# Expert tiles of two halves, and eight of four quarters, in a fused Mamba and mixture-of-experts layer

**Profiler page.** The page is one execution under the profiler, slowest core; times in us unless marked ns, Lnnn a source line. Parts: engine busy times, 40 slices in busy tenths (PEclk is TensorE's granted clock), DMA queues, the critical chain, the costliest instruction groups (busy, mean ns, idle before and its releaser), DMA issues.

```text
span 580.8 us, 10376 instructions
## 1 busy us (share of the span) xinstructions
PE 527.4 (91%) x3207; PEld 338.7 (58%) x3207; DVE 441.5 (76%) x889; ACT 368.8 (63%) x683; POOL 369.5 (64%) x273
## 2 busy tenths in 40 slices
PE   6998987899899899998997989999999999999982
PEld 6655564577577567576893445555555454555761
DVE  6888978999999999795973547776776666666375
ACT  3779976988888677336435656666666665666121
POOL 1937699999999996200013557776777667776243
PEclk9999998999999999997998989999999999999998
DMA  7039100000000000796374842332334533333293
GB/s 225 2 115 437 78 1 1 1 1 1 1 1 2 0 1 1 267 395 227 126 279 170 271 149 90 110 98 89 101 123 140 156 103 117 104 99 88 97 412 145
DMA packets 23150, 70.00 MB, mean 121 GB/s; under 512 B 5639, under 2 KB 9525, under 8 KB 22584
## 3 DMA queue, kind: packets, MB, share of 16 engines
q1 hardware_dynamic: 13224, 43.35, 20.7%
q0 software_dynamic: 7680, 21.51, 12.1%
q10 hardware_dynamic: 2192, 4.46, 2.0%
HBM read 56.85 MB, written 14.55 MB: 123 GB/s over the span
## 4 chain that ended last, share of the span: by engine, by line
PE 24%; POOL 21%; DVE 18%; issue 18%; DMA 9%; ACT 9%; DVEq 0%; POOLq 0%; SPq 0%; ACTq 0%
POOL dbu L1306 10%; DVE hs L1508 7%; PE ps L878 6%; PE ps L901 5%; DMA xg<-token_rows,gidx 4%; POOL xg L1359 4%; PE ps L735 3%; DMA expert_rows<-yb,sidx 3%; POOL expert_rows L1366 2%; DVE hs L1514 2%; ACT hct L1078 2%; DVE cacc L1453 2%; PE ps L936 2%; PE ps L891 2%; PE ps L785 2%
## 5 line engine op out<-in xcount | busy, mean ns | idle before, releaser
L1306 POOL TENSOR_TENSOR dbu<-dtu,bbc 128x1024 f32<-128x1024 f32 x63 | 147.5, 2369 | 15.8 <-DMA bbc<-b_scratch 12.9
L1508 DVE TENSOR_TENSOR_SCAN hs<-ps,dbu 128x1024 f32<-128x1024 f32 x64 | 143.7, 2276 | 11.7 <-issue 4.8
L1359 POOL DMA_INDIRECT xg<-token_rows,gidx x80 | 78.8, 985 | 91.3 <-DVE gidx L1751 60.0
L1214 ACT COPY second<-wexp 128x1216 f32 x80 | 96.5, 1206 | 59.1 <-PE ps L901 53.3
L1366 POOL DMA_INDIRECT expert_rows<-yb,sidx x80 | 81.2, 1015 | 51.3 <-issue 27.5
L878 PE MATMUL ps<-wexp,xt 128*64 x320 | 110.1, 466 | 1.8 <-ACT xt L1200 1.2
L878 PE MATMUL ps<-second,xt 128*64 128x352 f32 x320 | 110.2, 467 | 0.0
L901 PE MATMUL ps<-wexp,hT 88*64 x320 | 86.4, 393 | 0.0
L901 PE MATMUL ps<-second,hT 88*64 88x256 f32 x320 | 86.4, 393 | 0.0
L1078 ACT ACTIVATE hct<-ps,token_c 128x128 f32<-128x128 f32 x248 | 67.5, 385 | 21.3 <-PE ps L647 21.1
L1069 ACT ACTIVATE ps<-dt,a_sb 128x1020 f32<-128x1020 f32 x64 | 71.7, 1145 | 12.1 <-DVE hs L1508 12.0
(11 more groups left out here) (216 smaller groups left out, 856.3 us busy)
## 6 DMA issues: line engine op xcount, KB each, us to landing
wexp<-w_exp SPq DMA_DIRECT2D x32, 608.0 KB, 9.0
bbc<-b_scratch SPq DMA_DIRECT2D x1, 4096.0 KB, 17.3
yall<-expert_rows SPq DMA_DIRECT2D x8, 512.0 KB, 12.0
yall<-expert_rows ACTq DMA_DIRECT2D x8, 512.0 KB, 12.7
bbc<-b_scratch SPq DMA_DIRECT2D x1, 2048.0 KB, 14.0
bbc<-b_scratch SPq DMA_DIRECT2D x1, 1536.0 KB, 8.2
shared_hidden<-sg SPq DMA_DIRECT2D x1, 1536.0 KB, 6.6
h_back<-shared_hidden SPq DMA_DIRECT2D x6, 256.0 KB, 2.7
```

What stands on the lines that cost most here:

```text
L1214: nc.scalar.copy(second[:, j % WBUF, :], wexp[:, bass.ds(at, WE)]).then_inc(s_sec, 1)
L1306: nc.gpsimd.tensor_tensor(dbu[:, u % 4, :], dtu[:, u // NS % 2, :], bbc[:, u % NS, :], ALU.mult).then_inc(s_dbu, 1)
L1359: nc.gpsimd.indirect_dma_start(xg[:, j % XG, :], None, rows_d, bass.IndirectOffsetOnAxis(gidx[:, j:j + 1], 0)).then_inc(s_gat[j % XG], 16)
L1508: nc.vector.tensor_tensor_scan(hs[:, u % 4, :], pair(u % 2), dbu[:, u % 4, :], 0.0, ALU.mult, ALU.add).then_inc(s_scan, 1)
```

**Old kernel.**

| quantity | before |
|---|---|
| device time, median of 3 | 578.64 us |
| profiled execution: its own time, its span | 582.65 us, 580.8 us |
| PE busy, share of the span | 527.4 us, 91% |
| DVE busy, share | 441.5 us, 76% |
| ACT busy, share | 368.8 us, 63% |
| POOL busy, share | 369.5 us, 64% |
| granted TensorE clock, mean | 0.982 |

**Computes.**

```python
combine = _route(x, router_weight, e_bias)      # [1024, 32], 8 nonzero a row
def body(acc, ws):
    wg, wu, wd, cw = ws                         # wg, wu: [176, 256], wd: [256, 176]
    h = jax.nn.silu(x @ wg.T) * (x @ wu.T)
    return (acc + cw[:, None] * (h @ wd.T), None)
acc, _ = jax.lax.scan(body, jnp.zeros_like(x), (Wg, Wu, Wd, combine.T))
shared = jax.nn.silu(x @ sWg.T) * (x @ sWu.T) @ sWd.T
return (acc + shared).reshape(orig)
```

**Modification.** Experts' rows are rounded up to 32 instead of 64. An expert with 1 to 32 rows left over puts these into a quarter of a tile, so that there are 64 tiles of two halves and 8 of four quarters, 72 instead of 80. The quarter tiles are number 18 and every fifth one after it, and run on four groups of 32 TensorE columns. The weights of quarters two and four go into a buffer of their own, which ScalarE fills in four pieces, one in each of the four tiles before. VectorE computes the places of the left-over rows and the experts of the quarters in the index stage. The waits on loaded weights and the loads are regrouped, expert 24 is loaded before the tiles instead of during them and expert 30 the other way round, and the read-back for the shared expert starts at tile 54 instead of 40, one piece a tile.

```diff
-HALVES = (TOK * TOPK + E * (HR - 1)) // HR
-TILES = (HALVES + 1) // 2
+QR = P // 4
+PIECES = (TOK * TOPK + E * (QR - 1)) // QR
+MAIN = TOK * TOPK // P
+TILES = (PIECES + 3) // 4
+QTILES = TILES - MAIN
...
-EARLY_E, SECOND_E, THIRD_E, FREE_E = 13, 17, 24, 30
-GROUP_E = 4
+EARLY_E, SECOND_E, THIRD_E, FREE_E = 13, 17, 25, 31
+LOADS = (range(24), range(24, 25), range(25, 26), range(26, E))
+
+
+Q_FIRST, Q_EVERY = 18, 5
+NEEDED_AT = {0: 0, 2: 1, 9: 2, Q_FIRST - 4: 3}
+FIRST_HALF = (0,) * 24 + (4, 18) + (2 * (Q_FIRST - 4),) * 6
...
+def quartered(j):
+
+    k, rest = divmod(j - Q_FIRST, Q_EVERY)
+    return k if rest == 0 and 0 <= k < QTILES else None
+
+
+def column(j):
+
+    k = quartered(j)
+    return MAIN + k if k is not None else j - sum(quartered(i) is not None for i in range(j))
+
+
+def lanes(j):
+
+    return 2 if quartered(j) is None else 4
...
-                sp.wait_ge(s_dn, BACK_AFTER + 2 * i)
+                sp.wait_ge(s_dn, BACK_AFTER + i)
...
             def tile_gate_up(j, at):
 
-                if 2 * j < E and 2 * j % GROUP_E == 0:
-                    pe.wait_ge(s_wx[2 * j // GROUP_E], 16 * GROUP_E)
+                if j in NEEDED_AT:
+                    pe.wait_ge(s_wx[NEEDED_AT[j]], 16 * len(LOADS[NEEDED_AT[j]]))
                 pe.wait_ge(s_xt, j + 1)
                 pe.wait_ge(s_sec, j + 1)
+                if quartered(j) is not None:
+                    pe.wait_ge(s_third, 4 * (quartered(j) + 1))
                 if j >= 2:
                     pe.wait_ge(s_ht, j - 1)
+                n = lanes(j)
                 for k in range(KD):
-                    for h in range(2):
-                        mm = nc.tensor.matmul(ps[h * HR:(h + 1) * HR, GUB[j % 2], 0:GU],
-                                              xt[:, j % 2, k * P + h * HR:k * P + (h + 1) * HR],
-                                              second[:, j % WBUF, k * GU:(k + 1) * GU] if h else
-                                              wexp[:, bass.ds(at + k * GU, GU)], start=(k == 0), stop=(k == KD - 1),
-                                              skip_group_check=True)
+                    cols = slice(k * GU, (k + 1) * GU)
+                    for h in range(n):
+                        mm = nc.tensor.matmul(ps[h * P // n:(h + 1) * P // n, GUB[j % 2], 0:GU],
+                                              xt[:, j % 2, k * P + h * P // n:k * P + (h + 1) * P // n],
+                                              wexp[:, bass.ds(at + k * GU, GU)] if h == 0 else
+                                              second[:, j % WBUF, cols] if h == n // 2 else third[:, h // 2, cols],
+                                              start=(k == 0), stop=(k == KD - 1), skip_group_check=True)
...
+            def quarter_weights(q, piece):
+
+                lane, down = piece % 2, piece // 2
+                at, = weights_at(lane * ROWS + TILES + q, 1)
+                if q and down:
+                    act.wait_ge(s_dn, Q_FIRST + Q_EVERY * (q - 1) + 1)
+                elif q:
+                    act.wait_ge(s_gu, Q_FIRST + Q_EVERY * (q - 1) + 1)
+                if down:
+                    ins = nc.scalar.copy(third[0:HI, lane, KD * GU:WE], wexp[0:HI, bass.ds(at + KD * GU, WE - KD * GU)])
+                else:
+                    ins = nc.scalar.copy(third[:, lane, 0:KD * GU], wexp[:, bass.ds(at, KD * GU)])
+                ins.then_inc(s_third, 1)
...
+                for ahead_by in range(1, 5):
+                    if quartered(j + ahead_by) is not None:
+                        quarter_weights(quartered(j + ahead_by), 4 - ahead_by)
...
             dve.wait_ge(s_rank, 1)
-            after(nc.vector.tensor_scalar(tiles, count_ps, HR / 2 - 0.5, 1.0 / HR, ALU.add, ALU.mult))
-            after(nc.vector.tensor_scalar(tiles, tiles, BIG, BIG, ALU.add, ALU.subtract))
-            after(nc.vector.tensor_scalar(tiles, tiles, 1.0, None, ALU.max))
-            after(nc.vector.tensor_tensor_scan(upto, ones[:, 0:E], tiles, 0.0, ALU.mult, ALU.add))
-            after(nc.vector.tensor_tensor(base, upto, tiles, ALU.subtract))
-            after(nc.vector.tensor_scalar(base, base, float(HR), 1.0, ALU.mult, ALU.add))
-            baseb = base.rearrange("p (a e) -> p a e", a=1).to_broadcast([P, NT, E])
-            after(nc.vector.tensor_tensor(r3(rt[:, 1, :]), r3(rank_ps), baseb, ALU.add))
+            after(nc.vector.tensor_scalar(halves, count_ps, -0.5, 1.0 / HR, ALU.add, ALU.mult))
+            after(nc.vector.tensor_scalar(halves, halves, BIG, BIG, ALU.add, ALU.subtract))
+            nc.vector.tensor_tensor_scan(upto, par[:, OFF_FIRST:OFF_FIRST + E], halves, 0.0, ALU.max, ALU.add)
+            nc.vector.tensor_scalar(rows_in, halves, float(HR), -1.0, ALU.mult, ALU.add)
+            after(nc.vector.scalar_tensor_tensor(out=single, in0=halves, scalar=float(HR), in1=count_ps, op0=ALU.mult,
+                                                 op1=ALU.is_lt))
+            nc.vector.tensor_tensor_scan(singles, ones[:, 0:E], single, 0.0, ALU.mult, ALU.add)
+            nc.vector.tensor_scalar(over, upto[:, E - 1:E], 2.0 * MAIN, 2.0, ALU.max, ALU.mult)
+            nc.vector.tensor_tensor(begin, upto, halves, ALU.subtract)
+            after(nc.vector.tensor_tensor(r3(rt[:, 2, :]), r3(rank_ps), by_token(rows_in), ALU.is_gt))
+            nc.vector.scalar_tensor_tensor(out=jump, in0=singles, scalar=over, in1=single, op0=ALU.add, op1=ALU.subtract)
+            after(nc.vector.tensor_scalar(base, begin, float(HR), 1.0, ALU.mult, ALU.add))
+            nc.vector.scalar_tensor_tensor(out=jump, in0=jump, scalar=float(QR), in1=rows_in, op0=ALU.mult,
+                                           op1=ALU.subtract)
+            after(nc.vector.tensor_tensor(r3(rt[:, 1, :]), r3(rank_ps), by_token(base), ALU.add))
+            after(nc.vector.tensor_tensor(jump, jump, base, ALU.subtract))
+            after(nc.vector.tensor_tensor(r3(rt[:, 2, :]), r3(rt[:, 2, :]), by_token(jump), ALU.mult))
+            after(nc.vector.tensor_tensor(rt[:, 1, :], rt[:, 1, :], rt[:, 2, :], ALU.add))
...
+            ends = ct[0:ROWS, 8:10, :].rearrange("p a e -> p (a e)")
+            nc.vector.scalar_tensor_tensor(out=ct[0:ROWS, 8, :], in0=halves[0:ROWS, :],
+                                           scalar=par[0:ROWS, OFF_MAIN:OFF_MAIN + 1], in1=upto[0:ROWS, :], op0=ALU.mult,
+                                           op1=ALU.add)
+            after(nc.vector.tensor_scalar(ct[0:ROWS, 9, :], singles[0:ROWS, :], over[0:ROWS, :], 0.5, ALU.add, ALU.mult))
+            ended = ct[0:ROWS, 16:20, :].rearrange("p (h a) e -> p h (a e)", h=2)
             for h in range(2):
-                last = nc.vector.tensor_scalar(ct[0:SLOTS, 5 + h, :], upto[0:SLOTS, :],
-                                               par[0:SLOTS, OFF_IOTA + h:OFF_IOTA + h + 1], None, ALU.is_le)
+                last = nc.vector.tensor_scalar(ended[:, h, :], ends, par[0:ROWS, OFF_IOTA + h:OFF_IOTA + h + 1], None,
+                                               ALU.is_le)
             after(last)
-            nc.vector.tensor_reduce(ct[0:SLOTS, 7, 0:2], ct[0:SLOTS, 5:7, :], AX.X, ALU.add).then_inc(s_tec, 1)
+            after(nc.vector.tensor_reduce(ct[0:ROWS, 7, 0:2], ended, AX.X, ALU.add))
+            counts, wrapped = ct[0:ROWS, 7, 0:2], ct[0:ROWS, 7, 2:4]
+            after(nc.vector.tensor_scalar(counts, counts, par[0:ROWS, OFF_MAIN:OFF_MAIN + 1], None, ALU.add))
+            after(nc.vector.tensor_scalar(wrapped, counts, float(E), -float(E), ALU.is_ge, ALU.mult))
+            nc.vector.tensor_tensor(counts, counts, wrapped, ALU.add).then_inc(s_tec, 1)
...
+            def gated(j, experts):
 
                 dve.wait_ge(s_sgt, j + 1)
                 dve.wait_ge(s_gat[j % XG], 16 * (j // XG + 1))
                 if j >= 2:
                     dve.wait_ge(s_th, j - 1)
-                for h, e in enumerate(halves):
-                    rows = slice(h * HR, (h + 1) * HR)
+                for h, e in enumerate(experts):
+                    rows = lane_rows(j, h)
                     last = nc.vector.scalar_tensor_tensor(out=ht[rows, j % 2, :], in0=ps[rows, GUB[j % 2], I:GU],
                                                           scalar=xg[rows, j % XG, bass.ds(e + D, 1)],
                                                           in1=sgt[rows, j % 2, :], op0=ALU.mult, op1=ALU.mult)
                 last.then_inc(s_ht, 1)
...
+                experts = es[2 * (j % AHEAD):2 * (j % AHEAD) + 2]
+                if quartered(j) is not None:
+                    odd = experts_at(TILES + quartered(j), 1)
+                    experts = (experts[0], odd[0], experts[1], odd[1])
```

More of the change, by code:

```diff
@@ L57 @@
 HR = P // 2
-HALVES = (TOK * TOPK + E * (HR - 1)) // HR
-TILES = (HALVES + 1) // 2
+QR = P // 4
[3 more added lines that the diff above has]
+QTILES = TILES - MAIN
 SLOTS = TILES
+ROWS = TILES + QTILES
 AHEAD = 4
@@ L68 @@
 BOUNDED = "DVE takes the minimum with the last expert, and a sum of zeros and ones is not negative"
```

(116 more changed lines are left out.)

8 lines of the change are left out of this document (4 added, 4 removed).

**Effect.** The edit saved 2.6% of the run time.

| | before | after |
|---|---|---|
| device time, median (4 runs each) | 579.59 us | 564.52 us (562.22 to 566.32) |
| ratio, 95% interval | | 0.9737 (0.9697 to 0.9776) |
| profiled execution: its own time, its span | 582.65, 580.8 us | 563.62, 561.8 us |
| first gate and up product, first tile | 307.96 us | 308.72 us |
| the same, last tile | 537.53 us | 521.15 us |

A forecast was written before the change was run, and what follows sets the result against it. TensorE was taken to bound the expert stage. 578.6 us before, less 22.2 for 8 tiles, plus 2.4 for instructions, 2.0 for copies and 3.0 for the index stage made 563.8, predicted as 564 us, range 559 to 572.

The forecast's parts named there:

- 8 tiles of 2.77 us: Expert stage: 8 of 80 tiles removed, each 2.77 us between first gate and up products, saves 22.2 us, all on the path.
- 7.4 us of it back: Costs set against the saving: 2.4 us for TensorE's extra instructions, 2.0 for ScalarE's copies, 3.0 for the index stage.
- Four column groups side by side: Quarter tiles on TensorE: four quarters' products run at once; twice as many instructions cost 0.3 us a tile, 2.4 in all.
- ScalarE's copies at 2 us: Expert stage: each 0.70 us piece overruns ScalarE's idle time by a few tenths in up to 32 tiles, mostly hidden; 2 us.
- VectorE makes up its extra work in the next tile: Quarter tiles: four gated products of 0.40 us instead of two, and four destinations, 1.1 us more, made up next tile.
- The longer index stage at 3 us: Index stage, which TensorE waits for: VectorE's added steps 2.4 us, the expert table's five more up to 1.0, partly hidden; 3 us.

**Why the prediction came out right in total, and which of its steps did not.**

The change was forecast to save 8 tiles of 2.77 us, 22.2 us, and to give 7.4 us of it back, which made 564 us. It took 564.52 us, 15.2 us less than the kernel before. Below, the excess is the time that the starts of successive tiles lie apart beyond 2.77 us, summed over the 41 intervals into tiles 15 to 55 (numbered from 0), among which all quarter tiles lie; it is read from one trace of each kernel. Seven traces are compared: two without quarter tiles (the kernel before, and the same without its last 4 tiles) and five with them (the changed kernel and four variants of it). The excess is 1.83 us in the kernel before and 10.53 in the changed one, 8.7 us more.

- **The main cause is the number of tiles.** TensorE sets the pace of the tile stage, one tile in 2.77 us, and 8 tiles fewer are worth 22.2 us. Shown alone: the kernel before with its last 4 tiles left out ran its tiles in 11.26 us less and took 568.32 us, 11.9 us less.
- **Four column groups side by side: right.** The forecast put 0.3 us a quarter tile for more instructions, 2.4 us in all. With the other waits taken away, a quarter tile has 0.09 us on its way in, 0.04 out, 0.08 where its down product runs and 0.05 in the gate and up products behind that: 0.26 us, or 2.1 us in all.
- **ScalarE's copies at 2 us: wrong in its mechanism.** The forecast was that the pieces of copied quarter weights would overrun ScalarE's idle time. They took 0.78 and 0.62 us, near the 0.70 us forecast, but this was not the cost. What cost the time was that gate and up of a quarter tile wait for all four pieces, though the last two are the down product's, needed two tiles later, and that the fourth is copied behind the rows of the tile itself. With gate and up waiting for the first two pieces only, and the down product for the other two, the kernel took 560.66 us, and the excess fell by 10.53 - 5.61 = 4.9 us. With 28 of the 32 pieces left out instead it took 560.33 us, and the excess fell no further (6.33 us).
- **VectorE makes up its extra work in the next tile, at no cost: wrong.** Four gated products of 0.40 us instead of two delay the copying of an output, so GpSimd's store, so the gather queued behind it, and TensorE waits for the rows some tiles later. With two gated products in place of four the excess fell by 10.53 - 6.38 = 4.2 us. With this and the split wait together it fell to 1.94 us, which is the quarter tiles' own cost; the kernel before's 1.83 us are three single delays ahead of transposes of gathered rows. So in the traces the two causes are 8.6 us. The times show less of it: 562.85 us with two gated products, and 559.68 us with both, 4.8 us below the changed kernel. In the one trace of the latter the early tiles lost 7.5 us more than in the changed kernel's; for its other runs the difference stays open.
- **The longer index stage at 3 us: over-sized.** VectorE's placing did grow, but from the selection to TensorE's first product for the tables it is 8.75 us before and after, because before ScalarE was at the shared expert's work until 288.0 us anyway. From there to the tables it is 12.89 us before and 14.78 after, because TensorE runs at half its clock then; but the selection comes 0.8 us sooner, with no half clock ahead of it. So the first tile starts 0.76 us later in the profiled pair. In the one trace with quarter tiles in which TensorE kept its full clock while the tables were made, the time from the selection to the tables is only 0.45 us longer than before. The first tile starts at 307.92 to 309.05 us in four traces with quarter tiles (306.50 in a fifth) against 307.96 and 308.63 in two without.
- **Not in the forecast: less time behind the last tile.** From its first product to the span's end it is 43.27 and 42.36 us in the two traces without quarter tiles, and 40.6 to 40.8 in the five with them. The traces show where. In the final sums TensorE waits for the expert rows as they are read back; one of these waits is 1.86 us in the kernel before (1.70 without its last 4 tiles), and in the other five none between one group of eight products and the next is over 0.6 us. Before and after:

```profile
570.95 1.99 PE L941 MATMUL ps<-yall,idn 128*128 128x256 f32 x8 [1.86 <-DMA yall<-expert_rows]
```

```profile
553.24 2.00 PE L987 MATMUL ps<-yall,idn 128*128 128x256 f32 x8 [0.57 <-DMA yall<-expert_rows]
```

From the issue of the last output's store to the span's end it is then 4.30 and 3.65 us, against 2.98 to 3.08. Why these transfers took longer in the two traces was not tried.

So the wait for the late piece and VectorE's longer work, 8.6 us together where 2.0 stood, were under-sized, and the index stage, 0.8 us for 3.0, was over-sized. In the profiled pair the stage and its start give back 8.70 + 0.76 + 0.42 = 9.9 us (0.42 is in the last intervals) where 7.4 stood, 2.5 more. The end, on which the forecast was silent, brings 2.62 us, about as much: 22.16 - 9.88 + 2.62 = 14.9 us. So the number of tiles was forecast rightly, and it is luck that the errors in the rest cancel. The profiled pair shows 19.0 us in all, since in that profile of the kernel before the first tiles lost 4.1 us more: an early gather held TensorE up for 2.7 us and its clock fell after that. The profile's own time, 582.65 us, lies 3 us above the median.

**What to carry to other kernels.**

Where one engine sets the pace, price a stage by the interval of its first instruction from tile to tile; the excess of single intervals then shows costs that busy shares and named waits hide. When a buffer is filled in pieces, let each reader wait for its own pieces: one wait for all here cost some 0.6 us a time behind a copy that was not needed yet. Splitting a tile into four groups instead of two was nearly free on TensorE here (0.26 us of 2.77) and cost the engine that reads its results one instruction of 0.40 us more for each group; look at what queues in order behind that engine.

**What was not expected of the hardware.**

The stretches at half of TensorE's clock depend on the program in a way that waits alone do not explain. In both traces without quarter tiles TensorE is at 1.2 GHz in two stretches between 262 and 278 us and at 2.4 GHz while the tables are made; in four of the five with quarter tiles it is the other way round, with a mean clock of 0.58 of full speed from 288 to 304 us in the changed kernel. A wait of 1.58 us at 262 us went before the first fall in the kernel before:

```profile
262.40 0.82 PE L705 MATMUL ps<-idn,xn 128*128 128x128 f32 x3 [1.58 <-ACT xn L1120]
```

and the same wait, of 1.69 us, was followed by no fall in the changed kernel, though by one in the kernel before without its last 4 tiles, where it was 1.69 us too:

```profile
263.13 0.93 PE L745 MATMUL ps<-idn,xn 128*128 128x128 f32 x4 [1.69 <-ACT xn L1166]
```

In the changed kernel the clock fell after 290 us, behind the wait of 0.70 us that ends at 288 us. That wait is 0.69 to 0.71 us in the four traces in which the clock fell there, 0.28 us in the fifth with quarter tiles and nothing in the two without, in which it did not. Whether it makes the clock fall was not tried. What decides stays open. So a single profile's early tiles (3.1 to 10.6 us of excess in seven traces) should not be read as the change's doing.
